# Self-attention scores with one 32-row TensorE tile per head, and maxima 20 steps ahead

### What is the reference?

```python
# per batch element b (2 of them) and head h (16 of them), S = 512 tokens, DH = 8
q, k, v = split(x @ w_qkv + b_qkv)        # layers 2 and 3 also rotate q and k
score = q[b, h] @ k[b, h].T * DH ** -0.5  # 512 x 512; layer 2: upper triangle masked
prob = softmax(score)
out[b, h] = prob @ v[b, h]
```

### Which lines change?

Each head now has 32 rows of both operands. Of these, 24 hold the three stacked parts of its 8 features, every fourth row is for the maxima (rows 3 and 7 of a head's 32 take the high and low part of the negative maximum, against ones in the keys). The loads place the parts with a stride of four partitions. The products of a head read only its 32 rows. The keys of all four groups of heads stay loaded through the stage. VectorE adds the transposed maxima to the query operand in one 128x512 operation in the place of ScalarE's two operand copies. The maxima run 20 steps ahead of the scores, one maxima step per score step, and the units go through the heads of one batch element first.

```diff
-    neg_max = sb("neg_max", [P, QT, 4])
-    max_parts = sb("max_parts", [P, QT, 8], F32R)
+    neg_max = sb("neg_max", [P, 2, QT, 4])
+    max_cols = o_sums[:, :].rearrange("p (q c) -> p q c", q=QT)
...
# project_stage
-            if restore:
-                @block.gpsimd
-                def _(pool):
-                    pool.memset(QM[96:128, :, :].bitcast(F32), 0.0)
-                    marked_rows(pool)
+            @block.gpsimd
+            def _(pool):
+                pool.memset(x_lo[:, :].bitcast(F32), 0.0)
+                pool.memset(max_cols, 0.0)
+                pool.memset(KS[:, :, :, :].bitcast(F32), 1.0)
...
# attention_stage
-        units = [(b, g) for g in range(4) for b in range(B)]
+        units = [(b, g) for b in range(B) for g in range(4)]
...
-        LEAD = 4
-        LAST = NG - LEAD
-        TURN = LAST + 3
-        START = 1
-        COPY, RESULT, FLUSH = 2, 5, 9
+        LEAD = NG + 4
+        TURN, JOIN = 13, 14
+        VALUES, COPY, RESULT, FLUSH = 2, 3, 6, 9
...
+        def row_group(j):
+            return slice(32 * j, 32 * j + 32)
+
+        def max_tile(n):
+            u, i = divmod(n, NG)
+            q, j = divmod(i, NJ)
+            return u, q, (j + 2) % NJ
...
-                    for j in range(1, 4):
-                        pool.tensor_scalar(KS[0:96, s, j, :], k_base(g)[0:96, tok], K("stack")[0:96, j:j + 1],
-                                           None, ALU.mult).then_inc(*built.up())
...
+                    for c, name in enumerate(Q_STACK):
+                        sp.dma_start(q_base(u)[c:P:4, :].bitcast(F32),
+                                     parts[name][32 * g:32 * g + 32, tokens(u)].bitcast(F32)
+                                     ).then_inc(*q_loaded[u % 2].up(16))
...
# TensorE, a maxima step
-                    kr = slice(0, 96)
-                    ins = pe.matmul(bank[:, MX_BANKS[n % NX], 0:keys], query_op(u, j)[kr, q * P:(q + 1) * P],
-                                    key_op(u, j)[kr, 0:keys], start=True, stop=True)
+                    r, n_keys = row_group(j), (q + 1) * P if causal else S
+                    ins = pe.matmul(bank[:, MX_BANKS[n % NX], 0:n_keys], q_base(u)[r, q * P:(q + 1) * P],
+                                    keys(u)[r, 0:n_keys], start=True, stop=True)
...
# TensorE, a score step
-                    ins = pe.matmul(st[:, lo:S], key_op(u, j)[:, kt * P:(kt + 1) * P], query_op(u, j)[:, lo:S],
-                                    start=True, stop=True)
+                    ins = pe.matmul(st[:, lo:S], keys(u)[r, kt * P:(kt + 1) * P], q_full(u)[r, lo:S], start=True,
+                                    stop=True)
...
# TensorE, the order in a unit
-                        if n % NJ == 1 and u * QT + n // NJ >= 1:
+                        if u * NG + n + LEAD < NU * NG:
+                            max_step(u * NG + n + LEAD)
+                        if n % NJ == VALUES and u * QT + n // NJ >= 1:
                             values(*divmod(u * QT + n // NJ - 1, QT))
-                        if u + 1 < NU:
-                            for i in maxima_of(n):
-                                max_step(u + 1, i)
...
# VectorE
+                def join_maxima(u):
+                    dve.wait_ge(*mt_done.at(u + 1))
+                    if u >= 2:
+                        dve.wait_ge(*st_done.at((u - 1) * NG))
+                    dve.tensor_tensor(q_full(u), q_base(u).bitcast(F32), bank[:, MISC, :], ALU.add
+                                      ).then_inc(*q_joined.up())
...
# ScalarE
-                def maxima_rows(u):
-                    act.wait_ge(*mt_done.at(u + 1))
-                    act.copy(QM[96:104, u % 2, :], bank[0:8, MISC, :]).then_inc(*m_ready.up())
-
-                def build_first(u):
...
-                    act.copy(QM[0:96, s, :], q_base(g)[0:96, tok]).then_inc(*first_built.up())
-                    act.activation(KS[0:96, s, 0, :], k_base(g)[0:96, tok], ACT.Copy, scale=K("stack")[0:96, 0:1]
-                                   ).then_inc(*first_built.up())
...
# elsewhere
-        marked_rows(dve)
-        gate_spread(dve)
...
-                pool.memset(zeros[:, :], 0.0).then_inc(*v_clear.up())
-                pool.memset(QM[:, :, :].bitcast(F32), 0.0)
```

More of the change, by code:

```diff
@@ L64 @@
 CONSTS = [
-    ("ident", 128), ("rot", 128), ("headmask", 16), ("sel", 16), ("marks", 4), ("stack", 4), ("causal_s", 128),
+    ("ident", 128), ("rot", 128), ("headmask", 16), ("sel", 16), ("causal_s", 128),
     ("causal_st", 128), ("l1_cos", 512), ("l1_sin", 512), ("l2_cos", 512), ("l2_sin", 512), ("l3_cos", 1),
@@ L106, in shape_constants @@
     put("sel", (row == np.arange(16)) | (row == 32 + np.arange(16)))
-    put("marks", (row == 96 + np.arange(4)) | (row == 100 + np.arange(4)))
-    put("stack", (row % 32 // DH == np.arange(4)) & (row < 96))
     token = np.arange(P)
@@ L279, in steps, with gate_spread @@
         return step
[L281 to L286, removed]
-        marked_rows(dve)
-        gate_spread(dve)
-    def gate_spread(dve):
+    def gate_spread(eng):
         for e in range(16):
-            dve.tensor_scalar(sel[:, e, :], zeros[:, 0:P], K("sel")[:, e:e + 1], None, ALU.add)
+            eng.tensor_scalar(sel[:, e, :], ones128, K("sel")[:, e:e + 1], None, ALU.mult)
     with nc.Block() as block:
-        t_done, init_done = signals("t_done"), signals("init_done")
+        t_done = signals("t_done")
         @block.sync
@@ L509, in norm_stage, with project_stage @@
         signals.settle()
-    def project_stage(source, wq, wk, wv, bq, bk, bv, cos=None, sin=None, restore=False):
+    def project_stage(source, wq, wk, wv, bq, bk, bv, cos=None, sin=None):
         proj, raw, v_done, rotated, rot_used, hi_done = (
@@ L863, in reduce_maxima @@
                     dve.wait_ge(*mx_done.at(n + 1))
[L864 removed]
+                    dve.tensor_reduce(neg_max[:, 0, q, 1 - j:2 - j], bank[:, MX[n % 2], :], X_AXIS, ALU.max,
                                       negate=True).then_inc(*mx_used.up())
@@ L871, in split_maxima @@
                     hi, lo = max_wide[:, :, 0:65:64], max_wide[:, :, 1:66:64]
-                    step(dve.tensor_copy(hi.bitcast(F32R), neg_max[:, :, 0:2]))
-                    dve.tensor_tensor(lo.bitcast(F32R), neg_max[:, :, 0:2], hi, ALU.subtract
+                    step(dve.tensor_copy(hi.bitcast(F32R), neg_max[:, 0, :, 0:2]))
+                    dve.tensor_tensor(lo.bitcast(F32R), neg_max[:, 0, :, 0:2], hi, ALU.subtract
                                       ).then_inc(*mp_done.up())
@@ L969, in attention_stage @@
         NJ = 4
-        units = [(b, g) for g in range(4) for b in range(B)]
+        units = [(b, g) for b in range(B) for g in range(4)]
         NU = len(units)
-        MX_BANKS = [0, 1, 2]
-        ST_BANKS = [3, 4, 5]
+        NG = QT * NJ
+        MX_BANKS, ST_BANKS, PVB, MISC = (0, 1, 2), (3, 4, 5), 6, 7
         NX, NS = len(MX_BANKS), len(ST_BANKS)
-        NG = QT * NJ
-        PVB, MISC = 6, 7
-        LEAD = 4
-        LAST = NG - LEAD
-        TURN = LAST + 3
-        START = 1
-        COPY, RESULT, FLUSH = 2, 5, 9
@@ L983, in maxima_of @@
[L983 to L991, removed]
@@ L993, in attention_stage @@
-        GROUPS_AT_ONCE = 3
-        base_loaded = [signals(f"base_loaded{i}") for i in range(GROUPS_AT_ONCE)]
-        step_sig = signals("dve_step")
-        def key_op(u, j):
-            return KS[:, u % 2, j, :]
-        def query_op(u, j):
-            return QM[:, u % 2, :]
[L1003 to L1017, removed]
+        LEAD = NG + 4
+        TURN, JOIN = 13, 14
+        VALUES, COPY, RESULT, FLUSH = 2, 3, 6, 9
+        Q_STACK, K_STACK = ("q_hi", "q_lo", "q_hi"), ("k_hi", "k_hi", "k_lo")
@@ new lines, in attention_stage @@
+        (mx_done, mx_used, mp_done, mt_done, q_joined, st_done, exp_done, pv_done, o_ready, ot_done, on_done,
+         fl_done, fl_used) = (signals(n) for n in (
+             "mx_done", "mx_used", "mp_done", "mt_done", "q_joined", "st_done", "exp_done", "pv_done", "o_ready",
+             "ot_done", "on_done", "fl_done", "fl_used"))
+        q_loaded = [signals(f"q_loaded{i}") for i in range(2)]
+        k_loaded = [signals(f"k_loaded{g}") for g in range(4)]
+        step_sig = signals("dve_step")
@@ new lines, in tokens, with q_base, q_full, keys_of @@
+        def tokens(u):
+            return slice(units[u][0] * S, units[u][0] * S + S)
+        def q_base(u):
+            return x_lo[:, (u % 2) * HF:(u % 2 + 1) * HF]
+        def q_full(u):
+            return QM[:, u % 2, :]
+        def keys_of(g):
+            return KS[:, g // 2, 2 * (g % 2):2 * (g % 2) + 2, :].rearrange("p a n -> p (a n)")
+        def keys(u):
+            return keys_of(units[u][1])[:, tokens(u)]
+        def row_group(j):
+            return slice(32 * j, 32 * j + 32)
@@ L1021, in _, with load_queries @@
             def _(sp):
[L1022 to L1035, removed]
-                    if u >= 2:
```

(155 more changed lines are left out.)

12 lines of the change are left out of this document (2 added, 10 removed).

### What did one profiled run look like?

How to read it: one execution, slowest core, us unless ns; L and a number is a source line. 1 busy time by engine, 2 the same in 40 slices (tenths; PEclk the granted TensorE clock), 3 DMA queues, 4 the chain that set the end, 5 groups by cost and what they waited for, 6 DMA issues and landing times. The chain is left out here.

```text
span 1932.0 us, 20771 instructions
## 1 busy us (share of the span) xinstructions
PE 1533.5 (79%) x6779; PEld 981.2 (51%) x6779; DVE 1240.5 (64%) x2558; ACT 909.6 (47%) x1617; POOL 541.3 (28%) x410
## 2 busy tenths in 40 slices
PE   3887599986988888887954997978696967699767
PEld 2443477762444444456842554766474755344433
DVE  4664699983677777745555554746676967666344
ACT  2665477772333333332322563435565756266422
POOL 2221233310233333322222231314243422422110
PEclk8899599995999999997756897968887978699769
DMA  6000111101222232200012000002010100200000
GB/s 199 17 1 1 66 35 43 34 1 39 60 67 67 67 72 67 67 20 4 1 44 49 17 1 7 1 4 73 11 44 12 33 1 1 66 1 1 1 1 11
DMA packets 28560, 63.09 MB, mean 33 GB/s; under 512 B 6667, under 2 KB 9125, under 8 KB 27941
## 3 DMA queue, kind: packets, MB, share of 16 engines
q1 hardware_dynamic: 28021, 60.59, 11.6%
q10 hardware_dynamic: 432, 1.18, 0.3%
HBM read 26.62 MB, written 0.52 MB: 14 GB/s over the span
## 5 line engine op out<-in xcount | busy, mean ns | idle before, releaser
L1153 DVE TENSOR_REDUCE neg_max<-bank 128x1 f32<-128x512 f32 (+3 forms) x384 | 215.5, 617 | 142.7 <-PE bank L1056 89.8
L1217 ACT ACTIVATE probs<-bank 128x512 f32<-128x512 f32 (+3 forms) x384 | 192.4, 544 | 116.4 <-PE bank L1087 76.0
L1730 PE MATMUL bank<-operands,KS 128*128 128x512 f32 x768 | 224.5, 402 | 12.7 <-DVE operands L1770 12.6
L1770 DVE TENSOR_TENSOR operands<-att_feat,operands 128x512 fp32r<-128x512 f32 x256 | 223.8, 874 | 0.4
L1780 DVE TENSOR_TENSOR att_feat<-att_feat,bank 128x512 f32<-128x512 f32 x256 | 175.3, 685 | 50.5 <-ACT att_feat L1754 40.6
L1713 PE MATMUL bank<-QM,KS 128*128 128x512 f32 x512 | 206.6, 407 | 0.0
L1056 PE MATMUL bank<-KS,QM 96*128 96x512 f32 (+3 forms) x384 | 161.9, 472 | 43.4 <-ACT KS L1207 36.4
L1039 POOL TENSOR_SCALAR KS<-att_feat,consts 96x512 fp32r<-96x512 f32 x72 | 111.3, 1560 | 295.8 <-PE bank L1087 152.1
L1730 PEld LDWEIGHTS bank<-operands,KS 128*128 128x128 f32 x768 | 140.4, 188 | 57.7 <-DVE operands L1770 29.0
L1087 PE MATMUL bank<-QM,KS 128*128 128x512 f32 (+3 forms) x384 | 148.0, 419 | 24.3 <-ACT QM L1198 22.1
L1742 ACT CAST operands<-att_feat 128x512 fp32r<-128x512 f32 x256 | 156.8, 612 | 9.4 <-DVE att_feat L1780 9.4
(11 more groups left out here) (299 smaller groups left out, 2878.5 us busy)
## 6 DMA issues: line engine op xcount, KB each, us to landing
probs<-in_experts SPq DMA_DIRECT2D x32, 512.0 KB, 3.4
KS<-operands SPq DMA_DIRECT2D x96, 128.0 KB, 2.4
att_feat<-operands SPq DMA_DIRECT2D x63, 128.0 KB, 2.9
sel<-operands SPq DMA_DIRECT2D x48, 128.0 KB, 2.4
QM<-operands SPq DMA_DIRECT2D x24, 128.0 KB, 2.4
gate_parts<-operands SPq DMA_DIRECT2D x24, 128.0 KB, 2.4
weights<-in_weights SPq DMA_DIRECT2D x1, 2560.0 KB, 16.4
weights<-in_weights SPq DMA_DIRECT2D x1, 1992.0 KB, 8.1
```

Of the source, the lines that this page charges most:

```text
L1153: ins = dve.tensor_reduce(o, bank[:, MX_BANKS[n % NX], 0:keys], X_AXIS, ALU.max, negate=True)
L1217: act.activation(probs[:, kt % 2, j, lo:S], bank[:, ST_BANKS[m % NS], lo:S], ACT.Exp, scale=scale).then_inc(*exp_done.up())
L1730: ins = pe.matmul(bank[:, 6 + hf, :], weight_part(n, w)[:, fs], h_part[:, m % 4, x, :].bitcast(F32R), start=False, stop=(n == first + expe ...
L1770: dve.tensor_tensor(h_part[:, i % 4, 1, :].bitcast(F32R), h_buf[:, i % 3, :], h_part[:, i % 4, 0, :], ALU.subtract).then_inc(*lo_ok.up())
```

### What were the times without the change?

| | |
|---|---|
| time, median of 3 | 1942.28 us (1933.68 to 1947.76) |
| span of the profiled execution | 1932.0 us |
| TensorE matmul (PE) busy | 1533.5 us, 79% |
| TensorE weight load (PEld) busy | 981.2 us, 51% |
| VectorE (DVE) busy | 1240.5 us, 64% |
| ScalarE (ACT) busy | 909.6 us, 47% |
| GpSimd (POOL) busy | 541.3 us, 28% |
| maxima reductions, line 1153 | 384 in 215.5 us |
| exponentials, line 1217 | 384 in 192.4 us |
| maxima products, line 1056 | 384 in 161.9 us |
| score products, line 1087 | 384 in 148.0 us |

### Faster or slower?

The kernel now needs 5.6% more time.

The changed kernel takes 2046.16 us (median of 4) against 1940.74 us for the kernel before, timed on the same chip. The ratio is 1.0557, with a 95% interval from 1.0522 to 1.0592: it is slower by 5.6%, where 1882 us had been forecast.

The account below looks back on a forecast made before the run. VectorE was taken as the busiest engine that cannot be relieved, running on across seams. From 1942 us, 48 us (unmasked stages) and 16 us (causal) came off and 4 us (starts) was added: 1882 us, range 1848 to 1922 us.

Parts of the forecast that it names:

- the term for the causal stage: Causal stage: smaller reductions, 57.1 us for its 8 units, so an estimated 2 us saved a unit, 16 us in all.
- The strongest rival: TensorE's order binds, strided loads exposed at starts, units stay at 16 us: 1959 us; chance 0.05 for slower by over 1%.
- VectorE's stall at the seam between two units: Stages without a mask: VectorE idles about 4.0 us a unit, awaiting ScalarE's masked-key copy; the change takes this off.
- the addition of the maxima on VectorE: One added 128x512 operation a unit in place of ScalarE's small copy, estimated at 0.68 us like a reduction of that shape.
- The term for these stages: Two stages without a causal mask: a unit falls from 16.04 to 13.0 us, saving 3.0 us x 16 units = 48 us.
- the starts: Each stage's start: four more maxima and six strided loads on one queue give back about 1.5 us a stage, 4 us.

### Why was the prediction wrong?

**The main cause.** In the causal stage every score and every maxima product is followed by a mask product over all 128 rows of the array. The change made the former 32-row products and left the latter alone, so TensorE changes between the two forms, 32 rows and full array, at nearly every product, about 512 times, and at each change the next weight load waits until the product before it has nearly run through. The stage went from 148.4 to 278.1 us, which is more than the whole loss of 109.9 us in span. With the stage's products over all 128 rows, and everything else of the change kept, it takes 144.7 us and the kernel 1913.9 us against 2046.2. With the mask products put into the head's 32 rows instead, which leaves out three quarters of the mask, it takes 155.6 us and the kernel 1919.6 us. The Trainium skill says so in TensorEngine Tiling (Array Packing), section Key Properties: changing the tiling mode, as against the tile, drains the engine. The traces agree, with 0.44 us of idle time ahead of the load behind a product of 512 columns at 1.2 GHz.

**The clock multiplies it.** Through most of the causal stage the granted clock was 0.50 (1.2 GHz), where the kernel before had 0.99. A step of two products and their masks takes 0.60 us in the kernel before at 2.4 GHz, 1.06 us in the changed kernel in a short stretch at 2.4 GHz, and 1.67 us at 1.2 GHz. By this one pair of shapes 0.46 us of the 1.07 us lost is the change of form, and 0.61 us the clock on top. The low clock alone is not the cause: with the mask products left out the stage ran at 1.2 GHz through its 8 units but the last and took 156.1 us. Why the clock stayed low was not settled. The alternation of forms was not needed for it: with the 32-row products kept, the clock was 0.53 to 0.79 with the mask products in 32 rows and 0.50 without them, and it was 0.99 to 1.00 with all products on 128 rows. An extra full-array product a step did not raise it.

**The step of the prediction that failed** is the term for the causal stage. It was taken as a smaller copy of the other two, with VectorE as the limit there too, and 2 us saved a unit, for which no row of that stage was given. A unit there takes 30.3 us ((1271.59 - 1059.68) / 7 between the additions) against 13.9 us before: not 16 us saved in the stage but 129.7 us lost. The forecast counted what the change removes and adds and left out the 256 mask products, which it does not touch, but whose neighbours it changes. They stand unchanged in the code, with all rows (`identb[:, :]`), right under the products that became 32 rows.

**The strongest rival was half right.** The forecast named as the strongest case against it that TensorE's order would bind, with 32-row products no quicker than 96-row ones, for 1959 us. TensorE did bind, but only where full-array mask products stand between, and for 2046 us. In the other stages four 32-row products start within 0.02 us, and VectorE is the busiest engine (59.98 of 66 us in the middle of layer 0).

**What held, and one reading that did not.** In the stages without a mask VectorE's stall at the seam between two units (4.21 us in the kernel before) went, the addition of the maxima on VectorE cost 0.68 us as estimated, and a unit takes 12.80 us in layer 0, where 13.0 had been forecast and 16.04 was the time before. But the forecast laid the stall on ScalarE's copy of the masked keys. That copy ended at 71.81 us, and TensorE loaded the weights of the waiting maxima product at 72.25 us, just before the end of the value products ahead of it in its own order (72.31 us). So the size of the stall was read rightly, and the cause named for it was not the last wait. That the forecast unit time came out so close may owe as much to the maxima running ahead as to the copies that went; no run separates the two.

**The term for these stages was right in kind and too large.** 48 us were counted over 16 units; layers 0 and 3 gave 8.3 + 12.2 = 20.5 us. In layer 0 the seven steps from one unit's maxima in place to the next one's took 166.85 - 54.02 = 112.8 us before and 149.78 - 53.93 = 95.9 us in the changed kernel, so 17.0 us were saved there. Two things kept it from being more. The first two units ran at 1.2 GHz up to 80 us and took 15.5 and 17.0 us (the kernel before had full clock from 62 us on). And with maxima 20 steps ahead of the scores more is left when VectorE is done: from the last unit's maxima in place to the last copy it takes 175.33 - 149.78 = 25.6 us, partly at 1.2 GHz, against 184.34 - 166.85 = 17.5 us before. The way up to the first unit's maxima took 0.7 us longer, where 1.5 us a stage had been counted for the starts.

### What carries over to other kernels?

Before making some of TensorE's products row tiles, list everything that TensorE executes between them, also what the change does not touch: a full-array product between row tiles takes away their overlap and the hiding of weight loads, and it did so here for 133 us in one stage (278.1 us against 144.7 with all its products on 128 rows), clock included. Where such neighbours can't be moved or put into the same tile form, leave that stage on full-height operands; with only that stage's products on all 128 rows the kernel was 1.5% faster than before, with an interval of 0.8 to 2.2% (its heads were not separated there, so this is a time and not a finished kernel). And price a stage by its own rows, not by those of a stage that looks like it.

### What did the runs show of the hardware that was not expected?

- TensorE at work does not imply the full clock. In layer 0 of the kernel without mask products it was busy for 18.39 of 20 us with 32-row products and the value products, and the clock stayed at 0.50; in the changed kernel's causal stage it was busy for 58.00 of 58 us at 0.53. The Trainium skill's TensorE: Matmul & The Clock Gate, Part 1, has the clock released by how busy the engine has been; here being busy by the profile's count was not enough.
- A wait that looks like this one stood already in the kernel before, though no run tested its cause. The four value products (operands 128x32) take turns with 96-row and 128-row products there, and the load behind them waits 0.84 us idle at 2.4 GHz, whatever engine the profile names (at 72.25 us it names ScalarE's copy). In the changed kernel it is the same 0.84 us ahead of a 32-row product:

```profile
99.47 0.18 PEld L1057 LDWEIGHTS bank<-QM,KS 32*128 32x128 f32 x1 [0.84 <-ACT probs L1179]
```

- With the same instructions of layer 0 the clock rose near 80 us in one run and after 120 us in another, which moved the stage from 151.1 to 164.0 us. Differences of that size in such a stage need not come from the edit.
- 32-row products of four heads, weight loads included, start within 0.02 us of each other, and at 1.2 GHz this was also seen with 32-row mask products between them that accumulate into the same banks.
